# Four heads' context matmuls side by side: key tile by key tile into four column groups

**Profiler page.** One profiled execution on the slowest core, in us unless ns is written; L12 is line 12 of the kernel. 1 busy time (PEld: TensorE's weight loads), 2 busy tenths in 40 slices (PEclk: granted clock), 3 DMA queues, 4 the chain that ended last, 5 costly groups with the idle time before them and its releaser, 6 DMA issues. The chain is left out here.

```text
span 5223.1 us, 95069 instructions
## 1 busy us (share of the span) xinstructions
PE 4259.4 (82%) x30488; PEld 2619.2 (50%) x30488; DVE 2321.2 (44%) x6173; ACT 1589.9 (30%) x2684; POOL 897.6 (17%) x1890
## 2 busy tenths in 40 slices
PE   2199885789999999999997849984887699994788
PEld 1033342556665555555664323334886255553787
DVE  3255465444444444444444750005443467765443
ACT  2144412333333333333332124430111156661111
POOL 2133212000000000000000123322443300001443
PEclk9999976677777777777778869995998799995899
DMA  3321113210000000001100041111000211111000
GB/s 86 81 59 56 54 32 134 55 20 13 13 13 13 14 13 13 13 14 21 16 13 23 21 147 43 40 37 33 2 2 22 84 30 28 28 27 39 2 2 17
DMA packets 166992, 179.38 MB, mean 34 GB/s; under 512 B 26020, under 2 KB 140838, under 8 KB 166312
## 3 DMA queue, kind: packets, MB, share of 16 engines
q1 hardware_dynamic: 166696, 174.93, 13.2%
HBM read 96.18 MB, written 78.64 MB: 33 GB/s over the span
## 5 line engine op out<-in xcount | busy, mean ns | idle before, releaser
L1592 PE MATMUL rh_po<-rh_w,rh_v 128*32 128x512 f32 x1024 | 550.1, 641 | 7.7 <-DVE rh_w L1662 0.9
L1685 DVE CUSTOM_DVE_ANT_0 rh_ss<-rh_sc,rh_bf 128x512 f32<-128x512 f32 x512 | 334.9, 687 | 190.7 <-PE rh_sc L1574 190.7
L1582 PEld LDWEIGHTS rh_tr<-idf,rh_ss 128*128 128x128 f32 x2048 | 243.7, 153 | 308.6 <-issue 306.7
L1726 ACT COPY rh_w<-rh_tr 128x512 f32<-128x512 f32 x256 | 149.8, 585 | 801.3 <-PE rh_tr L1582 801.3
L1582 PE MATMUL rh_tr<-idf,rh_ss 128*128 128x128 f32 x2048 | 347.6, 307 | 26.6 <-issue 26.6
L1773 POOL COPY rh_v<-V 128x32 f32 (+1 forms) x128 | 26.4, 209 | 1817.0 <-PE rh_po L1592 1816.9
L1730 ACT ACTIVATE rh_ss<-rh_ss,rh_nm 128x512 f32<-128x512 f32 x512 | 327.3, 713 | 9.6 <-DVE rh_nm L1691 9.6
L492 PE MATMUL yh_po<-yh_w,yh_v 128*32 128x512 f32 (+3 forms) x1024 | 299.3, 436 | 0.0
L492 PE MATMUL mh_po<-mh_w,mh_v 128*32 128x512 f32 (+3 forms) x1024 | 298.7, 437 | 0.0
L492 PE MATMUL lh_po<-lh_w,lh_v 128*32 128x512 f32 (+3 forms) x1024 | 298.4, 437 | 0.0
L575 DVE TENSOR_SCALAR mh_c<-mh_sc 128x1280 f32<-128x1280 f32 x128 | 190.8, 1492 | 234.8 <-PE mh_sc L547 233.5
(11 more groups left out here) (432 smaller groups left out, 8532.8 us busy)
## 6 DMA issues: line engine op xcount, KB each, us to landing
mh_q<-QM SPq DMA_DIRECT2D x128, 72.0 KB
mh_k<-KM SPq DMA_DIRECT2D x128, 72.0 KB
QM<-ma_qpart SPq DMA_DIRECT2D x48, 128.0 KB, 2.3
rh_q<-QS SPq DMA_DIRECT2D x16, 384.0 KB
rh_k<-KS SPq DMA_DIRECT2D x16, 384.0 KB
lh_q<-QS SPq DMA_DIRECT2D x128, 48.0 KB, 1.7
lh_k<-KS SPq DMA_DIRECT2D x128, 48.0 KB, 1.8
yh_q<-QS SPq DMA_DIRECT2D x128, 48.0 KB, 1.7
```

Of the source, the lines that this page charges most:

```text
L1582: m = pe.transpose(tr[J % 2][:, I * P:(I + 1) * P], ss[:, b % R, I, J * P:(J + 1) * P], net.idf[:, :])
L1592: pe.matmul(po[b // U][VW * (b % U):VW * (b % U + 1), :], v1[:, b, J, :], w[:, J, :], start=J == 0, stop=J == NT - 1).then_inc(summed, 1)
L1685: v.tensor_tensor_reduce(ss[:, x, I, :], sc[I % 2][:, :], bf[:, I * S:(I + 1) * S], 1.0, -3e38, ALU.add, ALU.max, mx[:, x, I:I + 1]).then_ ...
L1726: a.copy(w[:, J, :], tr[1][:, :]).then_inc(weighed[1], 1)
```

**Timings so far.**

| what | value |
|---|---|
| median of 3 runs | 5,230.61 us (5,228.91 to 5,233.07) |
| profiled execution, span | 5,223.1 us |
| TensorE matmuls busy | 4,259.4 us (82%) |
| VectorE, ScalarE, GpSimd busy | 2,321.2, 1,589.9, 897.6 us |
| context matmuls mh, lh, yh (L492), 1,024 records each | 298.7, 298.4, 299.3 us |

**Task.**

```python
scores = jnp.einsum('bhqd,bhkd->bhqk', Q, K)
scores = jnp.clip(scores, -80.0, 80.0)
causal = jnp.tril(jnp.ones((S, S), dtype=bool))
scores = jnp.where(causal, scores, -jnp.inf)
weights = jax.nn.softmax(scores / jnp.sqrt(jnp.float32(d_qk)), axis=-1)
attn = jnp.einsum('bhqk,bhkd->bhqd', weights, V)
```

```python
# linear attention: q and k after elu + 1
kv_cum = jnp.cumsum(jnp.einsum('bhtd,bhte->bhtde', k, v), axis=2)
numerator = jnp.einsum('bhtd,bhtde->bhte', q, kv_cum)
denominator = jnp.einsum('bhtd,bhtd->bht', q, jnp.cumsum(k, axis=2))
```

**Modification.** The context of a head is no longer issued as a block. For each quad of four heads TensorE goes through the key tiles J, and in each issues the scores of one later head, in yh the transposes of one later head, and then the context matmul of key tile J of all four heads, which write four different groups of 32 partitions. The waits for the quad's values, weights and po stand ahead of its first key tile, and so for all four heads. The rings of w and v1 grow from 4 to W = 8 heads, summed counts in steps of four, the scores run one or two heads further ahead at the start, and the copy of po of each quad follows in the next turn, after the second head of the same place. No matmul is added, removed or resized.

```diff
 U = 4
 UT = 8
 R = 4
+W = 2 * R
 AHEAD = 3
 
 
...
         self.net, self.rows, self.queries, self.keys = ph.net, rows, queries, keys
         self.q = ph.sb("q", [rows, R, S], BF16)
         self.k = ph.sb("k", [rows, R, S], BF16)
-        self.v1 = ph.sb("v1", [P, R, NT, VW])
+        self.v1 = ph.sb("v1", [P, W, NT, VW])
         self.o = ph.sb("o", [P, UT // R, S])
         self.po = [ph.ps(f"po{i}", [P, S]) for i in range(UT // R)]
         self.loaded = [ph.sem(f"loaded{r}") for r in range(R)]
...
         g.wait_ge(self.made, BASE + 2)
 
     def pool_values(self, g, n, u, summed):
-        waited(self.net, g, (summed, n - R + 1))
-        g.tensor_copy(self.v1[:, u % R, :, 0:DH], self.net.V[:, bass.ds(n, 1), :, :].rearrange("p o j d -> p (o j) d"))\
+        waited(self.net, g, (summed, n - W + 1))
+        g.tensor_copy(self.v1[:, u % W, :, 0:DH], self.net.V[:, bass.ds(n, 1), :, :].rearrange("p o j d -> p (o j) d"))\
             .then_inc(self.valued, 1)
 
-    def context(self, pe, i, u, n, w, ready, summed):
-
-
-
-        pe.wait_ge(self.valued, BASE + n + 1)
-        if u % R == 0:
-            pe.wait_ge(self.copied, BASE + UT // R * i + u // R - 1)
-        at = VW * (u % R)
-        for J in range(NT):
-            pe.wait_ge(ready[J][0], BASE + ready[J][1])
-            m = pe.matmul(self.po[u // R][at:at + VW, J * P:], self.v1[:, u % R, J, :],
-                          w[:, DIAG[J]:DIAG[J] + S - J * P], start=J == 0, stop=J == NT - 1)
-        m.then_inc(summed, 1)
+    def context(self, pe, i, x, J, w, ready, summed):
+
+        if J == 0:
+            pe.wait_ge(self.valued, BASE + UT * i + R * (x + 1))
+            pe.wait_ge(self.copied, BASE + UT // R * i + x - 1)
+            for sem, value in ready:
+                pe.wait_ge(sem, BASE + value)
+        for r in range(R):
+            m = pe.matmul(self.po[x][VW * r:VW * (r + 1), J * P:], self.v1[:, R * x + r, J, :],
+                          w[:, R * x + r, DIAG[J]:DIAG[J] + S - J * P], start=J == 0, stop=J == NT - 1)
+        if J == NT - 1:
+            m.then_inc(summed, R)
 
     def act_copy(self, a, i, x, summed):
 
...
                 item(u, UT * i + u)
                 if after and (u or before is not None):
                     after((u - 1) % UT, UT * i + u - 1)
-                if u % R == 1 and (u > R or before is not None):
-                    self.act_copy(a, i if u > R else before, 0 if u > R else UT // R - 1, summed)
+                if u % R == 1 and before is not None:
+                    self.act_copy(a, before, u // R, summed)
 
         turn(0, None)
         with a.Fori(0, turns - 1) as i:
             turn(i + 1, i)
         if after:
             after(UT - 1, UT * turns - 1)
-        self.act_copy(a, turns - 1, UT // R - 1, summed)
+        for x in range(UT // R):
+            self.act_copy(a, turns - 1, x, summed)
 
 
 def heads_t(net, tag, width, queries, keys, clip, scale):
...
     with Phase(net, tag) as ph:
         hl = HeadLoads(ph, NC6 * width, queries, keys)
         c = ph.sb("c", [P, R, CAUSAL])
-        w = ph.sb("w", [P, R, 3 * S])
+        w = ph.sb("w", [P, W, 3 * S])
         w3 = w[:, :, :].rearrange("p r (x s) -> p r x s", x=3)
         sc = [ph.ps(f"sc{i}", [P, 3 * S]) for i in range(2)]
         scored, clipped, weighed, masked, summed = (ph.sem(x) for x in ("scored", "clipped", "weighed", "masked", "summed"))
...
 
             @block.tensor
             def _(pe):
-                def step(i, u, last):
-                    t = u + AHEAD
-                    if not last or t < UT:
-                        scores(pe, i + t // UT, t % UT, UT * i + t)
-                    hl.context(pe, i, u, UT * i + u, w[:, u % R, :], [(masked, UT * i + u + 1)] * NT, summed)
-
-                for u in range(AHEAD):
+                def quad(i, x, last):
+
+                    for J in range(NT):
+                        t = R * (x + 1) + J + 1
+                        if not last or t < UT:
+                            scores(pe, i + t // UT, t % UT, UT * i + t)
+                        hl.context(pe, i, x, J, w, [(masked, UT * i + R * (x + 1))], summed)
+
+                for u in range(R + 1):
                     scores(pe, 0, u, u)
                 with pe.Fori(0, N // UT - 1) as i:
-                    for u in range(UT):
-                        step(i, u, False)
-                for u in range(UT):
-                    step(N // UT - 1, u, True)
+                    for x in range(UT // R):
+                        quad(i, x, False)
+                for x in range(UT // R):
+                    quad(N // UT - 1, x, True)
 
             @block.vector
             def _(v):
...
             @block.scalar
             def _(a):
                 def item(u, n):
-                    a.wait_ge(summed, BASE + n - R + 1)
+                    a.wait_ge(summed, BASE + n - W + 1)
                     if clip is not None:
                         a.wait_ge(clipped, BASE + n + 1)
-                        a.activation(w[:, u % R, 0:CAUSAL], c[:, u % R, :], ACT.Exp, scale=scale).then_inc(weighed, 1)
+                        a.activation(w[:, u % W, 0:CAUSAL], c[:, u % R, :], ACT.Exp, scale=scale).then_inc(weighed, 1)
                     else:
                         a.wait_ge(scored, BASE + n + 1)
-                        a.copy(w[:, u % R, 0:CAUSAL], sc[u % 2][:, 0:CAUSAL]).then_inc(weighed, 1)
+                        a.copy(w[:, u % W, 0:CAUSAL], sc[u % 2][:, 0:CAUSAL]).then_inc(weighed, 1)
 
                 hl.act(a, item, summed)
 
...
-        w = ph.sb("w", [P, R, CAUSAL])
+        w = ph.sb("w", [P, W, CAUSAL])
...
 
             @block.tensor
             def _(pe):
-                def step(i, u, last):
-                    t = u + AHEAD
-                    if not last or t < UT:
-                        scores(pe, i + t // UT, t % UT, UT * i + t)
-                    if not last or u + 1 < UT:
-                        turn(pe, (u + 1) % UT, UT * i + u + 1)
-                    n = UT * i + u
-                    even = [(weighed, 2 * n + 1), (weighed, 2 * n + 2)]
-                    hl.context(pe, i, u, n, w[:, u % R, :], [even[0], (weighed_a, n + 1), even[1], (weighed_a, n + 1)], summed)
-
-                for u in range(AHEAD):
+                def quad(i, x, last):
+
+                    for J in range(NT):
+                        t, y = R * (x + 1) + J + 2, R * (x + 1) + J
+                        if not last or t < UT:
+                            scores(pe, i + t // UT, t % UT, UT * i + t)
+                        if not last or y < UT:
+                            turn(pe, y % UT, UT * i + y)
+                        done = UT * i + R * (x + 1)
+                        hl.context(pe, i, x, J, w, [(weighed, 2 * done), (weighed_a, done)], summed)
+
+                for u in range(R + 2):
                     scores(pe, 0, u, u)
-                turn(pe, 0, 0)
+                    if u >= 2:
+                        turn(pe, u - 2, u - 2)
                 with pe.Fori(0, N // UT - 1) as i:
-                    for u in range(UT):
-                        step(i, u, False)
-                for u in range(UT):
-                    step(N // UT - 1, u, True)
+                    for x in range(UT // R):
+                        quad(i, x, False)
+                for x in range(UT // R):
+                    quad(N // UT - 1, x, True)
 
             @block.vector
             def _(v):
...
-                    v.wait_ge(summed, BASE + n - R + 1)
+                    v.wait_ge(summed, BASE + n - W + 1)
-                        v.tensor_copy(w[:, u % R, part], tr[:, part]).then_inc(weighed, 1)
+                        v.tensor_copy(w[:, u % W, part], tr[:, part]).then_inc(weighed, 1)
...
-                    a.wait_ge(summed, BASE + n - R + 1)
-                    a.copy(w[:, u % R, S:2 * S], tr[:, S:2 * S]).then_inc(weighed_a, 1)
+                    a.wait_ge(summed, BASE + n - W + 1)
+                    a.copy(w[:, u % W, S:2 * S], tr[:, S:2 * S]).then_inc(weighed_a, 1)
```

More of the change, by code:

```diff
@@ L598, in _ @@
                         waited(net, g, (weighed, n + 1))
-                        three = w3[:, u % R, :, 0:P]
+                        three = w3[:, u % W, :, 0:P]
                         g.affine_select(out=three, in_=three, compare_op=ALU.is_ge, fill=0.0, base=0,
                                         pattern=[[0, 3], [1, P]], channel_multiplier=-1)
-                        last = w[:, u % R, DIAG[3]:DIAG[3] + P]
+                        last = w[:, u % W, DIAG[3]:DIAG[3] + P]
                         g.affine_select(out=last, in_=last, compare_op=ALU.is_ge, fill=0.0, base=0,
```

**Outcome.** The edit saved 3.7% of the run time.

The kernel takes 5,033.33 us (5,029.51 to 5,041.41, 4 runs) against 5,229.76 us (5,227.09 to 5,233.07, 4 runs) of the kernel before beside it: a ratio of 0.9625, with a 95% interval of 0.9611 to 0.9639, or 196 us less. The profiled execution's span is 5,027.8 us (5,223.1 us before). From the first context matmul of a stage to its last it was 370.3 us in mh before and is 340.5 us after; in lh 369.5 and 301.1 us; in yh 526.9 and 418.8 us. That is 29.8, 68.4 and 108.1 us less, 206.3 us in all; the rest of the program is 11 us longer in these two executions.

A forecast was written before the change was run, and what follows sets the result against it. TensorE was taken to bound all three stages; partly overlapping context records, less the mask wait, were to save 0.6, 0.75 and 0.65 us per head, 2.0 x 128 = 256 us, giving 4,975 us, range 4,780 to 5,130 us.

The forecast's parts named there:

- The direction: Whole kernel: faster, with chance 0.83; within 0.2% 0.07, slower 0.10.
- what bounded the stages: All three stages: TensorE bounds them, busy 368 of 372 us, 338 of 370 us and 526 of 530 us.
- its upper bound: All three stages, all four heads' records together: at most 183 + 191 + 163 = 537 us saved, next engine sets the end.
- The step on the overlap: Context matmuls per key tile: eight record lengths become five, 1.46 us per head in the first stage, 0.88 us saved.
- the 163 us that the forecast gave as its most: Third stage (yh): most to be saved if all four heads' records overlap, VectorE with 363 us setting the end.
- The net estimates per stage: Three stages: 0.6, 0.75 and 0.65 us saved per head, after the mask wait; 2.0 x 128 = 256 us.
- The wait for the fourth head's mask: Quad's first context waits for a chain of 1.27 + 0.52 + 0.29 us behind the fourth head's clip.
- The rival: Column groups take turns, nothing saved, mask chain uncovered in 32 quads: 93 us more, about 5,324 us; slower 0.10.

**Why the prediction was right in its sum, and wrong in its terms.**

**What was right.** The direction, and what bounded the stages. TensorE's context matmuls stood on the path in all three causal stages (mh, the clip stage; lh, the linear one; yh, the row-maximum one), and letting matmuls of different column groups run together made the kernel faster: 5,033 us against 4,975 us forecast, 196 us saved in place of 256 us. This overlap is the main cause of the 196 us, and it was isolated: with the same rings, waits and copies, but with the four key tiles of one head in a step instead of one key tile of four heads, the kernel took 5,232.75 us, 1.0004 of the kernel before (0.9993 to 1.0014). The forecast read the linear stage from a stretch that ran 50 us past the stage's end (TensorE busy 338 of 370 us, ScalarE 147 us); on the stage itself TensorE was busy 370.0 of 370 us and ScalarE 166.2 us. That bears on its upper bound, 204 us for this stage and not 191 us, and not on its sum.

**The step on the overlap was too small.** An f32 matmul stands in the trace as two records. The forecast let only a head's second record and the next head's first run together, so that the eight record lengths of a key tile of four heads became five. The trace shows little more than two: four records of 512 columns start together, the other four 0.45 us behind them, and TensorE's next work 1.00 us after the first, where a single record kept the next waiting for 0.43 us before. At full clock the context of a quad keeps TensorE for 1.00 + 0.78 + 0.57 + 0.36 = 2.7 us, from each key tile's first record to the next work, against 4 x 2.27 = 9.1 us before: a factor of 3.3, and 1.6 us less per head, not 0.88 us. The Trainium skill ("TensorE: Matmul & The Clock Gate", Part 3) says that tiles in different column groups run side by side at some 4 ns for each further one; this case's trace agrees as to the overlap, with two halves of four records in 1.07 us. Whether the records are issued half by half, or pass one another, the trace does not tell.

**Two costs were not in the sum, and took much of what the overlap could have given.** The first is the order of SyncE's queue. The change moved the copy of a finished quad half a turn (four heads) later; the quad's four stores stand ahead of the next loads in the same queue, wait for that copy, and take 1.73 us to issue. At 2.9 us per head, the pace before, this did not matter: without the overlap the copies came as late and the kernel was no slower than before. With the faster quads TensorE waited some 2 us per quad for q and k in the clip and the row-maximum stage (62 and 60 us in all). With the stores issued three heads later the kernel took 4,904.75 us: 128.6 us less, of which 74.5 us lie in the clip stage and 53.8 us in the row-maximum stage. The latter had then saved 161.9 us, close to the 163 us that the forecast gave as its most, with VectorE as the next bound. The second is the granted clock. Before, all three stages ran at full clock with TensorE busy. After, the linear stage runs at 0.50 (1.2 GHz) from its first context to its last and the clip stage at 0.62; a quad of the linear stage takes 9.6 us, where at full clock, after a burst of matmuls ahead of the stage, it took 5.5 to 6 us. The overlap alone does not force the low clock, though without it all three stages stood at 1.00: four more matmuls per head brought it to 0.99 in the linear stage with the overlap kept, and the row-maximum stage, which also overlaps and keeps its transposes between, never lost it.

**The net estimates per stage were wrong, and cancelled.** Forecast were 0.6, 0.75 and 0.65 us per head in the clip, linear and row-maximum stages, or 77, 96 and 83 us. Measured are 29.8, 68.4 and 108.1 us, 0.23, 0.53 and 0.84 us per head. The clip stage lost to the loads and the clock, the linear stage to the clock, and the row-maximum stage, which lost only to the loads, gained more than forecast since the overlap was larger. That the total came out in the range of 4,780 to 5,130 us is in part luck: an overlap set too low stood against two costs not seen.

**The wait for the fourth head's mask** was named at 2.1 us per quad in the clip stage (1.27 us of ScalarE, 0.52 and 0.29 us of GpSimd, of which the rows that the forecast names show the first only; the other two stand in the same trace, at 506.99 and 507.47 us). With the late loads taken away it is there, at 1.61 us where the clock is full and 36.5 us in the stage; in the changed kernel itself it is hidden behind the low clock and the loads (5.3 us in the whole stage). The rival, that the column groups take turns as before and the kernel gets slower, is refuted by the four records that start together and by the 196 us.

**What stays open.** What makes the clock fall and rise in these stages was not settled. With the stores later and a burst of 32 matmuls ahead, the linear stage held the full clock for 70 us and lost it after waits of no more than about 1 us; 180 us of uninterrupted work at the lower clock then did not bring it back. A 3.00 us wait for a load preceded its fall where the burst stood alone. In the clip stage, with the stores later and no burst, the clock rose by itself after 32 us and then fell within 2 us of nine out of ten waits for the mask, 1.3 to 1.6 us each. That added matmuls bring the clock back was shown; what it is about them that does so was not. And the relative stage, which nothing here edits, took 1,829 us in the changed kernel but 1,791 to 1,798 us in the three kernels with added matmuls in earlier stages; no cause was found.

**What to carry to other kernels.**

f32 matmuls with 32 output partitions belong next to matmuls of other column groups, issued group after group with all waits ahead: the context of four heads then took 2.7 us at full clock, where one head's took 2.27 us before. When one engine's work gets three times shorter, look again at what feeds it: a store that waits in the same queue ahead of the loads was free at 2.9 us per head and cost 128.6 us of 5,033 us here. And price the saved matmul work at the clock that is left when it is gone: read the granted clock of each stage before and after, since here the linear stage gained 68 us, where 32 quads at 5.5 to 6 us would, as an estimate, have taken some 185 us off its 369.5 us.

**What the runs showed of the hardware that was not expected.**

- TensorE can be busy without a gap and stay at the lower clock: 299.7 of 301 us at 0.50 in the linear stage, where the kernel before, with 2.34 us of context per head and no overlap, was granted 1.00.
- How the linear stage is entered showed for 70 us: with the stores later and after a burst of 32 matmuls, the same instructions ran at 1.00 for that long (5.5 to 6 us per quad), without the burst at 0.50 from the start to the end (9.6 us per quad). It is no rule for all work: without the overlap, or with four more matmuls per head, the stage was entered at 0.50 too, with no burst ahead, and was at 1.00 from its first 45 us on.
- Adding four 128 x 128 f32 matmuls (8 records) per head to TensorE cost the linear stage only 22 us in 301 us, since the granted clock rose from 0.50 to 0.99.
